# Lane rows broadcast from DRAM instead of transposed one-hots, and index copies moved from GpSimd to VectorE

## The edit

After the records are loaded (now in seven pieces), TensorE transposes the lanes of 128 tiles at a time, and the resulting rows go to a DRAM array. In scoring and in edges SyncE loads the lane rows of 8 tiles to all 128 partitions at once, and VectorE compares them with the partition's number, which gives the transposed one-hot directly: the transposes of one-hots and ScalarE's copies of them are gone. In edges one small transpose, of the attributes, stays; the untransposed one-hot is built straight in float32 and in another order (a tile's 128 nodes side by side, where they were four elements apart), in place of a bf16 one-hot that was widened. VectorE copies a whole group's indices in one instruction, and GpSimd issues the group's gathers one after the other. Three groups ahead stand the index copies.

```diff
 
 NG = NT // G
+LB = -(-NT // P)
...
 def load_records(c):
 
+
+
+
     nc = c.nc
-    (s_r,) = semaphores(nc, c.sems, "records_in")
-    with nc.Block() as block:
-        @block.vector
-        def _(dve):
-            dve.wait_ge(s_r, 16)
-            dve.tensor_copy(c.lane[:, :], c.rec[:, :, C_SL])
-
-        @block.sync
-        def _(sp):
-            sp.dma_start(c.rec[:, :, :].rearrange("p t r -> p (t r)"), c.rec_dram[:, :]).then_inc(s_r, 16)
-            sp.wait_ge(s_r, 16)
+    s_r = semaphores(nc, c.sems, " ".join(f"records_in{j}" for j in range(LB)))
+    s_l, s_t, s_row, s_out = semaphores(nc, c.sems, "lanes_taken lanes_turned lane_rows lanes_out")
+    with ExitStack() as t:
+        rows = t.enter_context(nc.sbuf_tensor("lane_rows", [P, LB, P], BF16))
+        ps = [t.enter_context(nc.psum_tensor(f"ps_lanes{b}", [P, 1024], BF16)) for b in range(2)]
+        with nc.Block() as block:
+            @block.sync
+            def _(sp):
+                for j in range(LB):
+                    t0, n = j * P, min(P, NT - j * P)
+                    sp.dma_start(c.rec[:, t0:t0 + n, :].rearrange("p t r -> p (t r)"),
+                                 c.rec_dram[:, t0 * R:(t0 + n) * R]).then_inc(s_r[j], 16)
+                for j in range(LB):
+                    t0, n = j * P, min(P, NT - j * P)
+                    sp.wait_ge(s_row, j + 1)
+                    sp.dma_start(c.lanes_dram[t0:t0 + n, :], rows[0:n, j, :]).then_inc(s_out, 16)
+                sp.wait_ge(s_out, 16 * LB)
+
+            @block.vector
+            def _(dve):
+                for j in range(LB):
+                    t0, n = j * P, min(P, NT - j * P)
+                    dve.wait_ge(s_r[j], 16)
+                    dve.tensor_copy(c.lane[:, t0:t0 + n], c.rec[:, t0:t0 + n, C_SL]).then_inc(s_l, 1)
+
+            @block.tensor
+            def _(pe):
+                for j in range(LB):
+                    t0, n = j * P, min(P, NT - j * P)
+                    pe.wait_ge(s_l, j + 1)
+                    wait_count(pe, s_row, j - 1)
+                    pe.transpose(ps[j % 2][0:n, 0:P], c.lane[:, t0:t0 + n], c.identb[:, :]).then_inc(s_t, 1)
+
+            @block.scalar
+            def _(act):
+                for j in range(LB):
+                    n = min(P, NT - j * P)
+                    act.wait_ge(s_t, j + 1)
+                    act.activation(rows[0:n, j, :], ps[j % 2][0:n, 0:P], ACT.Copy).then_inc(s_row, 1)
+
+
+def lanes_of(c, t0, n):
+
+
+    flat = c.lanes_dram.rearrange("t n -> (t n)")
+    return row_vector(flat[bass.ds(t0 * P, n * P)], n * P)
 
...
     with ExitStack() as t:
         sb = lambda n, s, d: t.enter_context(nc.sbuf_tensor(n, s, d))
-        oh = sb("sc_oh", [P, 2, P, SG], BF16)
+        lane_rows = sb("sc_lane_rows", [P, 2, SG * P], BF16)
         oht = sb("sc_oht", [P, 2, SG, P], F32)
...
+            @block.sync
+            def _(sp):
+                def lanes(g, r):
+                    wait_count(sp, s_oht, g - 1)
+                    sp.dma_start(lane_rows[:, r % 2, :], lanes_of(c, g * SG, SG)).then_inc(s_lr[r % 2], 16)
+                each_group(sp, lanes, rings=2, groups=NS)
+
             @block.gpsimd
             def _(pool):
                 pool.memset(c.idt[:, 0:1], -5.0).then_inc(s_init, 1)
 
-                def index(g, r, k):
-                    pool.tensor_copy(idx[:, r, k:k + 1], c.rec[:, bass.ds(g * SG + k, 1), C_DST]).then_inc(s_idx, 1)
-
                 def gather(g, r):
+                    pool.wait_ge(s_idx, g + 1)
                     wait_count(pool, s_prod, g - RING + 1)
-                    ahead, slot, there = group_at(g, r, 1, NS)
-                    if there:
-                        wait_count(pool, s_k[slot], (ahead - slot) * (16 * SG // RING))
+                    pool.sem_inc(s_turn, 1)
                     for k in range(SG):
-                        if there:
-                            index(ahead, slot, k)
-                        pool.wait_ge(s_idx, SG * g + k + 1)
-                        pool.sem_inc(s_turn, 1)
                         pool.indirect_dma_start(kg[:, r, k * F:(k + 1) * F], None, c.k_dram[:, :],
                                                 bass.IndirectOffsetOnAxis(ap=idx[:, r, k:k + 1], axis=0)
                                                 ).then_inc(s_k[r], 16)
-                for k in range(SG):
-                    index(0, 0, k)
                 each_group(pool, gather, groups=NS)
 
             @block.vector
             def _(dve):
                 dve.wait_ge(s_init, 1)
 
+                def index(g, r):
+                    dve.tensor_copy(idx[:, r, :], c.rec[:, bass.ds(g * SG, SG), C_DST]).then_inc(s_idx, 1)
+
                 def one_hots(g, r):
-                    wait_count(dve, s_tr, g - 1)
-                    lane_onehot(dve, c, g * SG, SG, oh[:, r % 2]).then_inc(s_oh, 1)
+                    dve.wait_ge(s_lr[r % 2], (g - r) * 8 + 16 * (r // 2 + 1))
+                    wait_count(dve, s_q, g - 1)
+                    dve.tensor_scalar(oht[:, r % 2].rearrange("p k n -> p (k n)"), lane_rows[:, r % 2, :], c.pid[:, 0:1],
+                                      None, ALU.is_equal).then_inc(s_oht, 1)
 
...
                 def step(g, r):
-                    for by, work in ((0, product), (3, one_hots), (0, dots), (0, ids), (-2, breaks),
+                    for by, work in ((0, product), (3, index), (2, one_hots), (0, dots), (0, ids), (-2, breaks),
                                      (0, add_mask)):
                         at, slot, there = group_at(g, r, by, NS)
                         if there:
@@ -820,11 +863,6 @@
...
-                def one_hots(g, r):
-                    act.wait_ge(s_tr, g + 1)
-                    wait_count(act, s_q, g - 1)
-                    act.activation(oht[:, r % 2].rearrange("p k n -> p (k n)"), pst[:, :], ACT.Copy).then_inc(s_oht, 1)
-
...
-                def step(g, r):
-                    for by, work in ((2, one_hots), (-1, lines)):
-                        at, slot, there = group_at(g, r, by, NS)
-                        if there:
-                            work(at, slot)
-                each_group(act, step, lead=2, lag=1, rings=2, groups=NS)
+                each_group(act, lines, rings=2, groups=NS)
 
             @block.tensor
             def _(pe):
-                def turn(g, r):
-                    pe.wait_ge(s_oh, g + 1)
-                    wait_count(pe, s_oht, g)
-                    for k in range(SG):
-                        ins = pe.transpose(pst[:, k * P:(k + 1) * P], oh[:, r % 2, :, k], c.identb[:, :])
-                    ins.then_inc(s_tr, 1)
-
...
                 def step(g, r):
-                    for by, work in ((2, turn), (1, queries), (-1, lines)):
+                    for by, work in ((1, queries), (-1, lines)):
                         at, slot, there = group_at(g, r, by, NS)
                         if there:
                             work(at, slot)
-                each_group(pe, step, lead=2, lag=1, rings=2, groups=NS)
+                each_group(pe, step, lead=1, lag=1, rings=2, groups=NS)
...
-        oht = sb("ed_oht", [P, 2, G + 1, P], BF16)
+        lane_rows = sb("ed_lane_rows", [P, 2, 2 * GP], BF16)
+        ohf = sb("ed_ohf", [P, RING, G, P], F32)
+        oht = sb("ed_oht", [P, RING, G, P], BF16)
+        att = sb("ed_attr_t", [P, 2, P], BF16)
         idx = sb("ed_idx", [P, RING, G], I32)
         bg = sb("ed_bg", [P, RING, G * F], F32)
...
+                def lanes(g, r):
+                    if r % 2 == 0:
+                        wait_count(sp, s_oht, g - 2)
+                        sp.dma_start(lane_rows[:, r // 2, :], lanes_of(c, g * G, 2 * G)).then_inc(s_lr[r // 2], 16)
+                each_group(sp, lanes, rings=2)
+
             @block.gpsimd
             def _(pool):
                 pool.memset(attr[:, :, :], 0.0).then_inc(s_pad, 1)
 
-                def index(g, r, k):
-                    pool.tensor_copy(idx[:, r, k:k + 1], c.rec[:, bass.ds(g * G + k, 1), C_DST]).then_inc(s_idx, 1)
-
                 def gather(g, r):
+                    pool.wait_ge(s_idx, g + 1)
                     wait_count(pool, s_z, g - RING + 1)
-                    ahead, slot, there = group_at(g, r, 1)
-                    if there:
-                        wait_count(pool, s_b[slot], (ahead - slot) * (16 * G // RING))
+                    pool.sem_inc(s_turn, 1)
                     for k in range(G):
-                        if there:
-                            index(ahead, slot, k)
-                        pool.wait_ge(s_idx, G * g + k + 1)
-                        pool.sem_inc(s_turn, 1)
                         pool.indirect_dma_start(bg[:, r, k * F:(k + 1) * F], None, c.b_dram[:, :],
                                                 bass.IndirectOffsetOnAxis(ap=idx[:, r, k:k + 1], axis=0)
                                                 ).then_inc(s_b[r], 16)
-                for k in range(G):
-                    index(0, 0, k)
```

(66 more changed lines are left out.)

## The program it belongs to

```python
q = (node_features @ Wq.T + bq).reshape(N, H, D)
k = (node_features @ Wk.T + bk).reshape(N, H, D)
scores = jnp.sum(q[src] * k[dest], axis=-1) / jnp.sqrt(jnp.float32(D))
scores = scores + attention_mask
...
row, col = (edge_idx[0], edge_idx[1])
edge_in = jnp.concatenate([x[row], x[col], edge_features], axis=-1)
h = jax.nn.silu(edge_in @ eW1 + eb1)
edge_feat = jax.nn.silu(h @ eW2 + eb2)
agg = jax.ops.segment_sum(edge_feat, row, num_segments=x.shape[0])
```

## Where the time went without the edit

| what | before |
|---|---|
| median of 3 runs | 5705.29 us (5701.82 to 5710.53) |
| the profiled execution: time, span | 5700.26 us, 5698.5 us |
| mean granted TensorE clock | 0.751 |
| GpSimd busy over the span | 4244.2 us (74%) |
| TensorE busy | 3219.6 us (56%) |
| VectorE busy | 2319.8 us (41%) |
| ScalarE busy | 962.4 us (17%) |
| scoring, 1380 to 2512 us: TensorE, VectorE, ScalarE, GpSimd busy | 497.62, 341.32, 139.25, 996.35 us |
| the same stretch: granted clock, DMA share | 0.63, 0.20 |
| edges, 4471 to 5594 us: TensorE, VectorE, ScalarE, GpSimd busy | 1028.81, 428.56, 371.38, 986.44 us |
| the same stretch: granted clock, DMA share | 0.99, 0.20 |

### Profiler output for the unedited kernel

The page is one execution under the profiler, slowest core; times in us unless marked ns, Lnnn a source line. Parts: engine busy times, 40 slices in busy tenths (PEclk is TensorE's granted clock), DMA queues, the critical chain, the costliest instruction groups (busy, mean ns, idle before and its releaser), DMA issues. The chain is left out here.

```text
span 5698.5 us, 90649 instructions
## 1 busy us (share of the span) xinstructions
PE 3219.6 (56%) x23500; PEld 2810.3 (49%) x23501; DVE 2319.8 (41%) x5904; ACT 962.4 (17%) x1718; POOL 4244.2 (74%) x5768
## 2 busy tenths in 40 slices
PE   6444444442444444422666666566626599999996
PEld 5333333331333343422555555555524488888884
DVE  7555555552333333348333333333323533333334
ACT  0111111110111111101111111111102233333332
POOL 0688888886888888851888888888850588888882
PEclk9766666665666666656777778877766799999998
DMA  2200000001111122210444444444452112122222
GB/s 82 105 11 11 11 11 11 11 11 66 49 48 48 48 48 48 48 31 7 35 35 35 35 35 35 35 35 35 35 95 81 36 49 49 49 49 49 49 49 60
DMA packets 279100, 238.54 MB, mean 42 GB/s; under 512 B 57299, under 2 KB 247184, under 8 KB 278671
## 3 DMA queue, kind: packets, MB, share of 16 engines
q0 software_dynamic: 198144, 170.19, 19.8%
q1 hardware_dynamic: 78030, 54.69, 3.1%
q10 hardware_dynamic: 2880, 13.11, 0.6%
HBM read 144.08 MB, written 93.71 MB: 42 GB/s over the span
## 5 line engine op out<-in xcount | busy, mean ns | idle before, releaser
L1069 POOL DMA_INDIRECT sums_dram<-we_merged_rows,we_idx x832 | 1286.2, 1546 | 420.7 <-issue 181.4
L655 POOL DMA_INDIRECT records_dram<-rec_out,row_idx x784 | 776.5, 990 | 207.9 <-POOL rec_out L642 164.8
L762 POOL DMA_INDIRECT sc_k<-k_rows_dram,sc_idx x832 | 826.2, 993 | 131.3 <-POOL sc_idx L750 118.0
L1701 POOL DMA_INDIRECT ed_bg<-b_rows_dram,ed_idx x832 | 807.6, 971 | 131.5 <-POOL ed_idx L1689 126.8
L1220 PE MATMUL ps_merged<-we_rows,we_same_dst 128*128 128x129 f32 x1664 | 334.3, 363 | 587.6 <-issue 439.4
L1220 PEld LDWEIGHTS ps_merged<-we_rows,we_same_dst 128*128 128x128 f32 x1664 | 285.3, 258 | 623.3 <-issue 613.9
L853 PE MATMUL ps_oht<-identb,sc_oh 128*128 128x128 bf16 x832 | 111.3, 313 | 673.2 <-DVE sc_oh L698 672.0
L1122 DVE SCALAR_TENSOR_TENSOR we_firsts<-we_merged_rows,lane_unmark,two_marks 128x4 f32<-128x4 f32 x208 | 46.3, 222 | 1013.8 <-ACT we_merged_rows L1165 1013.8
L789 DVE TENSOR_TENSOR sc_prods<-ps_q,sc_k 128x1024 f32<-128x1024 f32 x104 | 127.3, 1225 | 791.9 <-DMA sc_k<-k_rows_dram,sc_idx 791.9
L853 PEld LDWEIGHTS ps_oht<-identb,sc_oh 128*128 128x128 bf16 x832 | 85.9, 163 | 701.1 <-DVE sc_oh L698 541.0
L1830 PE MATMUL ps_ed_s<-ed_ohf,ed_efs 128*128 128x128 f32 x1664 | 429.0, 414 | 1.4 <-ACT ed_efs L1774 1.4
(11 more groups left out here) (283 smaller groups left out, 7265.8 us busy)
## 6 DMA issues: line engine op xcount, KB each, us to landing
sc_k<-k_rows_dram,sc_idx POOLq DMA_INDIRECT x832, 2.5
sums_dram<-we_merged_rows,we_idx POOLq DMA_INDIRECT x832, 3.3
ed_bg<-b_rows_dram,ed_idx POOLq DMA_INDIRECT x832, 2.6
sums_dram<-zero_rows ACTq DMA_DIRECT2D x20, 640.0 KB, 10.2
records_dram<-rec_out,row_idx POOLq DMA_INDIRECT x784
co_rows<-sums_dram SPq DMA_DIRECT2D x48, 256.0 KB, 4.0
records_dram<-rfill SPq DMA_DIRECT2D x16, 416.0 KB, 6.9
records<-records_dram SPq DMA_DIRECT2D x1, 6656.0 KB, 18.7
```

The lines of the kernel that those rows point to most:

```text
L655: pool.indirect_dma_start(c.rec_rows, bass.IndirectOffsetOnAxis(ap=idx[:, b, j:j + 1], axis=0), out[:, b, j, :], None, bounds_check=SLOTS ...
L762: pool.indirect_dma_start(kg[:, r, k * F:(k + 1) * F], None, c.k_dram[:, :], bass.IndirectOffsetOnAxis(ap=idx[:, r, k:k + 1], axis=0)).the ...
L1069: pool.indirect_dma_start(c.acc_dram[k][:, :], bass.IndirectOffsetOnAxis(ap=idx[:, r, k:k + 1], axis=0), rows[:, r, k, 0:F], None, compute ...
L1701: pool.indirect_dma_start(bg[:, r, k * F:(k + 1) * F], None, c.b_dram[:, :], bass.IndirectOffsetOnAxis(ap=idx[:, r, k:k + 1], axis=0)).the ...
```

## Expected

The prediction took GpSimd's chain of gathers to bound scoring and edges. From 5705 us it took off 54 us in scoring and 63 us in edges and added 5 us before scoring: 5593 us, stated as 5590 us, range 5250 to 5650.

## Timing with the edit

Run time went down by 2.2%.

The changed kernel took 5574.73 us (median of 8 runs, 5568.72 to 5577.49), beside 5701.59 us for the kernel before (8 runs, 5695.39 to 5710.53). The ratio is 0.9775, 95% interval 0.9765 to 0.9786: 127 us less, where 5590 us were forecast. The profiled execution took 5574.69 us with a span of 5572.9 us.

What follows compares the result with a forecast made beforehand.

Steps and rivals of the forecast that it cites:

- What bounds the stages: Scoring and edges: GpSimd's chain of gathers sets the pace, 1129 and 1120 us; ScalarE's copies are off the path.
- The gap: Between gathers in scoring and edges: about 0.30 us idle stays without index copies, as between weighing's indirect DMAs (0.31 us).
- the forecast's 54 and 63 us: Savings forecast from gather plus a 0.30 us gap, 832 times: scoring to 1075 us, edges to 1057 us.
- The rival on the fast side: Weighing's gap comes from waits and increments; with 0.1 us, scoring takes 907, edges 890, kernel about 5260 us; no separate chance.
- The size of a gather: In scoring, each of 832 gathers was taken to keep 0.99 us, for 1075 us with the 0.30 us gap.
- the same term: In edges, each of 832 gathers was taken as 0.97 us, for 1057 us with the 0.30 us gap.
- The start of scoring: Before scoring, the lanes' transposes and stores were estimated to add perhaps 5 us.
- The slower side: Scoring and edges: VectorE's comparisons and broadcast loads disturb gathers, gather and gap average 1.40 us, kernel 5790 us; slower: 0.07.

## Afterwards

### Why the prediction was right

**What bounds the stages was right.** The step said that GpSimd's stream of gathers sets the pace of scoring and of edges, and that TensorE's and ScalarE's relief would be off the path. With the index copies moved to VectorE alone, and every transpose kept, the kernel took 5564.21 us, 140 us less than the 5704.22 us beside it. With the lane rows alone, and the copies left between the gathers, it took 5726.57 us, 22 us more. So the main cause of the whole change's 127 us is that GpSimd's own copies no longer stand between its gathers: what stands between them shrank by 51 us in scoring and 60 us in edges. The lane rows bring nothing. Beside the copies moved alone they take some 10 us back, which the ratios' overlapping intervals do not show, but the traces do: the span is 9.1 us longer with them, the gathers of edges 8.3 us and the way to the first gather of scoring 4.2 us. TensorE's busy time in the edge stage of the changed kernel fell from 1028.81 us (in 1123 us) to 819.08 us (in 1070 us) and became waiting for gathered rows.

**The gap was right, and it is why the gain is small.** The step took over a gap of 0.31 us from the weighing stage, where indirect DMAs follow one another, and did not count the 0.36 us between two gathers (a copy of 0.21 us and 0.15 us behind it) as saved. In the changed kernel the gap is 0.30 us, with no wait and no increment between seven of eight gathers. From the first gather to the last, with the gathers' own time taken off, there remained 303.9 us in scoring and 313.5 us in edges before, and 253.2 us in each after: 51 and 60 us less. That is the part that the forecast's 54 and 63 us were made of. The rival on the fast side, that the gap belongs to waits and increments, would have brought some 5260 us; it is refuted by those 0.30 us. A copy of eight indices made by GpSimd once a group filled the gap to 0.20 + 0.17 us, which is 0.07 us for each copy and not 0.37. The stated range, 5250 to 5650 us, took in that rival too, so the time alone would not have decided between the two; the gap does.

**The size of a gather was missed in scoring.** The step kept the gather's mean of 0.99 us, for 54 us less in that stage; it measured 80.5 us less (1129.1 to 1048.6), because the mean fell to 0.957 us, 30 us over 832 gathers. About 11 us of it is the median, 0.957 us behind a copy and 0.944 us in a row. The rest is VectorE's one-hot comparison. A gather that starts while it runs is held up, to 1.47 us in the timeline after and 1.41 us in this pair of lines of the kernel before:

```profile
2024.70 0.68 DVE L698 TENSOR_TENSOR sc_oh<-iota_by_tile,lanes 128x1024 bf16<-128x1024 bf16 x1
2024.80 1.41 POOL L762 DMA_INDIRECT sc_k<-k_rows_dram,sc_idx  x1 [0.15 <-issue]
```

Of the 104 third gathers of a group 73 were over 1.1 us before, 78 gathers in all; after, it was 15 in all. Taking the comparison out of the kernel before, with all else of the stage left, brought the longest gather to 1.012 us and the kernel from 5699.35 to 5664.37 us. The changed kernel has the comparison still, 0.75 us long. That it mostly misses the gathers' starts is luck of the beat, 1.25 us from gather to gather where it was 1.31 us. It is not the new comparison: with the old one kept and the copies moved 23 gathers of scoring were long, and with the new one and the copies left in place 83. With one GpSimd copy more per group, 66 were long again and the kernel took 5619.66 us.

Of this the Trainium skill's page "SBUF — State Buffer", under "Who interferes with whom", says that VectorE and GpSimd share a pair of ports by an exclusive lock: when VectorE works in a mode that uses both of its ports, whichever issues first holds the pair for its whole instruction and the other blocks. The trace agrees in one direction: the gather that started 0.01 us ahead of the comparison took 0.94 us, and the one that started 0.09 us behind it took 1.47 us. (Not sharply: 16 gathers that started up to 0.08 us behind a comparison's start took 0.94 or 0.95 us.) In the other direction it does not: the comparison that started while a gather ran took its usual 0.75 us, and one gather of the changed kernel, at 1927.49 us, took 1.33 us although the comparison began 0.46 us behind its start. The page also infers that a comparison of two tensors, which takes the pair's read side alone, leaves descriptor generation (GpSimd's work for a DMA) free. Here the old comparison was of that kind, and it is the one whose removal took the long gathers away, so for an indirect DMA the measurement decides against it. Whether it is the reading of the indices that waits, no run shows.

**In edges the same term went the other way.** 63 us less were forecast and 55.5 us measured. The gathers' median fell from 0.967 to 0.944 us too, but 64 of them were over 1.1 us where 3 had been, so their busy time rose from 807.6 to 812.3 us. The 63 long ones of the steady part all overlap VectorE's new float32 comparison of 0.68 us. Most of their number comes with the new beat: with the old comparisons kept and the copies moved, 53 were long. What the new comparison adds is length, since those over 1.1 us took 1.15 us on average there and take 1.31 us in the changed kernel; the busy time of all was 804.0 us there.

**A wait was missed.** The prediction did not see that GpSimd would wait for VectorE's first indices of edges, 9.41 us, behind the zeroing of the node sums and the bias. The first copy put ahead of it brought the first gather 8 us forward and the span from 5572.9 to 5565.4 us. The start of scoring, put at 5 us more, measured 2.3 us.

The sum was 54 + 63 - 5 = 112 us. By the spans it was 80.5 + 55.5 - 2.3 - 10.3 (the stretch before edges, with that wait) + 2.2 (softmax, weighing and the end) = 125.6 us. That the two sums come within 14 us of each other is in part luck, since the misses had different signs: 26.5 us too little in scoring, 7.5 us too much in edges, and 10.3 us of the stretch before edges not counted.

The slower side did not come about: gather and gap together average 1.26 us in scoring and 1.28 us in edges, not 1.40.

What stays open is why an indirect DMA takes 0.30 us to follow another when a copy can follow at once; no run changed that gap. Open too is where VectorE's comparisons would fall in other shapes of this loop: the counts of long gathers show that it matters, but no run moved the comparison by itself.

### What to carry to other kernels

Before counting a small instruction between two long ones as a cost, and the gap behind it with it, look in another stage for the same long instruction without it: here 0.36 us with the copy stood against 0.30 us without, and five sixths of the apparent gain was not there. Relief of an engine that waits for the bound one buys nothing, however much of it there is, and its replacement can disturb the bound engine: VectorE's comparisons lengthened GpSimd's gathers by up to half a microsecond each. When work moves to another engine, look also at the first instance, since it may stand behind that engine's setup.

### What the runs showed of the hardware

- Indirect DMAs issued by GpSimd in a row, with 512 bytes for each of 128 rows, start every 1.25 us (0.94 + 0.30) with nothing between them. In the weighing stage, with waits between them, the gap is 0.31 us behind DMAs of 1.54 us. A copy of 0.20 us starts at once behind a gather, whether it takes one index or eight, and the next DMA follows it by 0.15 to 0.17 us.
- In scoring, the gathers that started 0.1 us or more behind the start of a VectorE comparison of 0.68 or 0.75 us, with at least 0.3 us of it to run, mostly ended 0.8 us or a little more behind the comparison's end, so one took up to 1.47 us for 0.94; one that started 0.01 us ahead was not held up. In the kernel before, 73 gathers started with over 0.3 us of VectorE's product (1.22 us, one input in PSUM) to run, and 24 with as much of its reduction (1.21 us), and none of them took over 0.96 us. During VectorE's zeroing of 5.29 us, with the indices copied ahead of it, two gathers ran in 1.01 and 0.97 us, and the third, which started 2.57 us into it, took 3.61 us. In the kernel before it was GpSimd's index copy 2.55 us into the zeroing that took 2.85 us for 0.20. Why what started earlier was free no run shows.
- Float32 matmuls whose moving operand, the one-hot, has its elements four apart took 2.08 us for eight instructions, and 1.06 to 1.15 us with it contiguous, at a granted clock of 1.00 in each. In the run that moved the copies and kept the old layout they took 2.08 us still.
